# Cross-attention and FFN on one core: a third PSUM bank pair for the second row-maxima job, and another share of the score seeding

**Profile.** The page is one execution under the profiler, slowest core; times in us unless marked ns, Lnnn a source line. Parts: engine busy times, 40 slices in busy tenths (PEclk is TensorE's granted clock), DMA queues, the critical chain, the costliest instruction groups (busy, mean ns, idle before and its releaser), DMA issues.

```text
span 1347.2 us, 20221 instructions
## 1 busy us (share of the span) xinstructions
PE 1307.7 (97%) x7316; PEld 683.9 (51%) x7316; DVE 820.0 (61%) x1084; ACT 916.3 (68%) x1176; POOL 956.3 (71%) x480
## 2 busy tenths in 40 slices
PE   7989999999999999999999999999999979999998
PEld 3334444444444444444444444444444638787876
DVE  5456666666666666676666666666676485454432
ACT  3348878777878787787788778878888653324142
POOL 0008999999999999999999999999999741010100
PEclk9999999999999999999999999999999989999999
DMA  5241112011201121012112111201331220210000
GB/s 161 71 142 49 33 32 65 33 33 33 81 32 37 31 70 33 32 40 66 32 33 65 32 33 33 88 25 41 112 105 45 86 75 9 94 57 22 1 16 16
DMA packets 59733, 70.56 MB, mean 52 GB/s; under 512 B 14321, under 2 KB 42036, under 8 KB 59636
## 3 DMA queue, kind: packets, MB, share of 16 engines
q1 hardware_dynamic: 53780, 64.17, 15.2%
q10 hardware_dynamic: 5856, 5.11, 1.2%
HBM read 51.57 MB, written 17.69 MB: 51 GB/s over the span
## 4 chain that ended last, share of the span: by engine, by line
PE 91%; ACT 3%; DVE 3%; issue 2%; DMA 0%; SPq 0%; ACTq 0%; DVEq 0%
PE ps_o L1493 27%; PE ps_s L1480 21%; PE ps_x L1350 12%; PE ps_x L1587 7%; PE ps_s L1587 4%; PE ps_o L1408 4%; PE ps_s L1559 3%; PE ps_s L1335 2%; PE ps_o L1397 2%; PE ps_o L1399 2%; PE ps_s L1337 2%; PE ps_o L1430 1%; PE ps_x L1355 1%; PE ps_x L1367 1%; ACT prob L910 1%
## 5 line engine op out<-in xcount | busy, mean ns | idle before, releaser
L692 POOL TENSOR_TENSOR acc<-acc,prob 128x1024 f32<-128x1024 f32 x343 | 817.1, 2382 | 60.6 <-ACT prob L910 11.5
L1079 DVE TENSOR_REDUCE mxh<-ps_x 128x2 f32<-128x1024 f32 x374 | 458.5, 1226 | 301.2 <-PE ps_x L1350 297.0
L910 ACT ACTIVATE prob<-ps_s,keybias 128x1024 f32<-128x1024 f32 x416 | 441.3, 1111 | 131.3 <-PE ps_s L1480 128.6
L1493 PE MATMUL ps_o<-prob,vp 128*64 128x512 f32 x1664 | 403.9, 606 | 0.0
L890 ACT ACTIVATE ps_s<-shift 128x512 f32<-128x512 f32 (+1 forms) x400 | 309.3, 814 | 0.0
L1350 PE MATMUL ps_x<-kh,qh 64*128 64x512 f32 x748 | 185.1, 491 | 2.8 <-DVE mxh L1079 1.4
L1493 PEld LDWEIGHTS ps_o<-prob,vp 128*64 128x64 f32 x1664 | 101.1, 136 | 170.6 <-issue 160.7
L1480 PE MATMUL ps_s<-qh,kh 64*128 64x512 f32 x832 | 169.4, 402 | 7.5 <-DVE ps_s L1180 5.7
L1350 PEld LDWEIGHTS ps_x<-kh,qh 64*128 64x128 f32 x748 | 69.7, 183 | 197.2 <-DVE mxh L1079 122.3
L1180 DVE COPY ps_s<-shift 128x512 f32<-128x512 f32 (+1 forms) x216 | 155.7, 724 | 16.7 <-ACT prob L910 16.6
L1480 PE MATMUL ps_s<-ql,kh 64*128 64x512 f32 x832 | 165.1, 391 | 0.0
(11 more groups left out here) (161 smaller groups left out, 1176.2 us busy)
## 6 DMA issues: line engine op xcount, KB each, us to landing
shift<-m_scratch SPq DMA_DIRECT2D x32, 512.0 KB, 3.7
rb<-r_scratch SPq DMA_DIRECT2D x64, 128.0 KB, 3.0
o_scratch<-o_sb SPq DMA_DIRECT2D x32, 256.0 KB, 2.1
otb<-o_scratch SPq DMA_DIRECT2D x4, 2048.0 KB, 8.3
v_scratch<-vsb SPq DMA_DIRECT2D x13, 512.0 KB, 3.2
vp<-v_scratch SPq DMA_DIRECT2D x8, 832.0 KB, 5.1
xs<-in_x SPq DMA_DIRECT2D x4, 512.0 KB, 6.6
xres<-in_x ACTq DMA_DIRECT2D x1, 2048.0 KB, 10.2
```

Source lines behind the costliest of these rows:

```text
L692: gp.tensor_tensor(a, so_far, term, ALU.add).then_inc(sums_p, 1)
L910: act.activation(prob[:, slot(u, s), :, :], ps_s[s % S_BUFS][:, :, :], ACT.Exp, bias=keybias[:, kt:kt + 1], scale=SCALE).then_inc(p_made, 1)
L1079: dve.reduce_max(mxh[:, :, i // MXF, i % MXF], ps[:, :, 0:MXW], AX.X).then_inc(x_free, 1)
L1493: last = pe.matmul(ps_o[qb % 2][rows(g), :], vp[u][:, kt, rows(g)], prob[:, slot(u, s), g, :], start=(kt == 0), stop=(kt == KT - 1))
```

**Old kernel.**

| what | us |
|---|---|
| median of 3 runs | 1351.09 (1351.04 to 1351.2) |
| the profiled execution | 1349.0, span 1347.2 |
| PE busy | 1307.7 (97%) |
| DVE busy | 820.0 (61%) |
| ACT busy | 916.3 (68%) |
| POOL busy | 956.3 (71%) |
| DVE row maximum, ps_x (L1079) | x374, mean 1.226 |
| DVE seed (L1180) | 128x512, mean 0.684 |
| ACT seed (L890) | one head mean 0.601, both heads mean 1.027 |
| POOL add (L692) | x375, mean 2.38; POOL product by 1/sum (L699) mean 1.287 |
| waits of POOL in its timeline from 120 to 1040 us | 12, together 6.98 |

**Task.**

```
x = x + layer_norm(attention(layer_norm(layer_norm(x)), ctx)) * g   # x 2048x256, ctx 1601x192
#   16 heads of 64, q = x@Wq, k,v = ctx@Wkv, one null key: 1602 keys
#   sim = q k^T * 64**-0.5 ; softmax over keys ; @ v ; @ Wout
x = x + ffn(layer_norm(x))                                          # 256 -> 1024 -> 1024 -> 256, +-1 weights
```

**Change tried.** The two `ps_o` banks and the two of `ps_x` become one tensor of four banks, so that a post job can lie in one `ps_x` bank and the idle `ps_o` bank (`ps_m`). It does so in 17 cycles of a pair (13 of the last). In those, VectorE takes the pre job's maximum one head at a time, the head whose bank the post job needs first; the post job waits for that half only, and the spare job waits for the post job's maximum. Apart from that, in all cycles until late in the last pair, VectorE seeds a head of a cycle's second step and ScalarE both heads of the first and the other of the second.

```diff
--- before.py
+++ after.py
@@ -82,6 +82,13 @@
             if x < len(stream):
                 plan[c][where].append((x, stream[x]))
                 x += 1
+    blocked = (7, 20) if last else (7, 20) + tuple(c + 1 for c in K_AT + Q_AT)
+    third = 0
+    for c in range(CYCLES):
+        plan[c]["third"] = None
+        if c not in blocked and plan[c]["post"] and plan[c]["pre"][0][1][2] < MXJ - 1:
+            plan[c]["third"] = third
+            third += 1
     y = 0
     for c in range(CYCLES):
         jobs = []
@@ -100,13 +107,13 @@
             assert x >= len(stream)
             plan[c]["C"].append((x, C_AT.index(c)))
             x += 1
-    return plan, x, y
-
-
-PLAN_FIRST, X_FIRST, Y_FIRST = plan_pair(True, False)
-PLAN, X_PAIR, Y_PAIR = plan_pair(False, False)
-PLAN_LAST, X_LAST, Y_LAST = plan_pair(False, True)
-assert X_FIRST == X_PAIR
+    return plan, x, y, third
+
+
+PLAN_FIRST, X_FIRST, Y_FIRST, THIRD_FIRST = plan_pair(True, False)
+PLAN, X_PAIR, Y_PAIR, THIRD_PAIR = plan_pair(False, False)
+PLAN_LAST, X_LAST, Y_LAST, _ = plan_pair(False, True)
+assert X_FIRST == X_PAIR and THIRD_FIRST == THIRD_PAIR
 
 
 def plan_head():
@@ -149,6 +156,11 @@
     return 1 - ended % 2, ended
 
 
+def third_bank(c):
+
+    return spare_bank(c)[0] if c else 0
+
+
 def y_before(plan, step):
 
     return sum(len(plan[i]["spare"]) for i in range(step // 2 + 1))
@@ -178,7 +190,7 @@
 
     k, odd = divmod(step, 2)
     if k < ALL_BY_VECTOR:
-        return k + 1, 2 * k + 1 + odd
+        return k + odd, 2 * k + 1 + odd
     return ALL_BY_VECTOR + 2 * (k - ALL_BY_VECTOR) + 1 + odd, 2 * ALL_BY_VECTOR
 
 
@@ -351,8 +363,10 @@
 
 
         ps_s = [psum(f"ps_s{r}", [P, 2, 512]) for r in range(S_BUFS)]
-        ps_o = [psum(f"ps_o{r}", [P, 512]) for r in range(2)]
-        ps_x = psum("ps_x", [P, 2, 512])
+        ps_ox = psum("ps_ox", [P, 4, 512])
+        ps_o = [ps_ox[:, 3 * r, :] for r in range(2)]
+        ps_x = ps_ox[:, 1:3, :]
+        ps_m = [ps_ox[:, 2 * r:2 * r + 2, :] for r in range(2)]
         ps_tr = ps_c = [ps_s[0][:, g, :] for g in range(2)]
         ps_v = [ps_s[1][:, g, :] for g in range(2)]
         ps_t = ps_o
@@ -376,7 +390,7 @@
         vh_made, vh_free = sem("vh_made"), sem("vh_free")
         v_stored = [sem(f"v_stored{r}") for r in range(2)]
         ln_stats, ln_var, ln_sd, ln_rs, ln_out = sem("ln_stats"), sem("ln_var"), sem("ln_sd"), sem("ln_rs"), sem("ln_out")
-        x_made, x_free = sem("x_made"), sem("x_free")
+        x_made, x_free, x_half_free = sem("x_made"), sem("x_free"), sem("x_half_free")
         y_job_made, y_job_free = sem("y_job_made"), sem("y_job_free")
         w_loaded = [sem(f"w_loaded{u}") for u in range(2)]
         v_loaded = [sem(f"v_loaded{u}") for u in range(2)]
@@ -425,6 +439,10 @@
             if pair is None:
                 return j
             return X_PAIR * pair[0] + HEAD_X + j
+
+        def post_bank(c, plan):
+
+            return ps_x if plan[c]["third"] is None else ps_m[third_bank(c)]
 
         def head_x(j):
 
@@ -886,7 +904,7 @@
                         act.wait_ge(x_free, HEAD_X)
                     else:
                         act.wait_ge(vh_free, 2 * KT)
-                    heads = slice(0, 2) if s % 2 else slice(1, 2)
+                    heads = slice(1, 2) if s % 2 else slice(0, 2)
                     act.activation(ps_s[s % S_BUFS][:, heads, :], shift[qb % 2][:, heads, :], ACT.Copy).then_inc(seeded_a, 1)
 
             def body(pair, plan, first, last):
@@ -1068,14 +1086,18 @@
                 dve.wait_ge(q_lo, QB * nxt + c + 1)
                 dve.sem_inc(y_job_free, 1)
 
-            def maxima(j, job, pair, ps):
+            def maxima(j, job, pair, ps, halves=None):
 
                 dn, qb, i = job
                 at = x_count(j, pair)
                 if i == 0 and pair is not None or qb:
                     dve.wait_ge(mx_made, blocks(0 if pair is None else pair[0] + dn, qb))
                 dve.wait_ge(x_made, at + 1)
-                if i < MXJ - 1:
+                if halves is not None:
+                    g, h = halves
+                    dve.reduce_max(mxh[:, g, i // MXF, i % MXF:i % MXF + 1], ps[:, g, 0:MXW], AX.X).then_inc(x_half_free, 1)
+                    dve.reduce_max(mxh[:, h, i // MXF, i % MXF:i % MXF + 1], ps[:, h, 0:MXW], AX.X).then_inc(x_free, 1)
+                elif i < MXJ - 1:
                     dve.reduce_max(mxh[:, :, i // MXF, i % MXF], ps[:, :, 0:MXW], AX.X).then_inc(x_free, 1)
                 else:
                     dve.reduce_max(mxh[:, :, :, MXF], ps[:, :, 0:4 * MXR].rearrange("p g (t k) -> p g t k", k=MXR), AX.X).then_inc(x_free, 1)
@@ -1168,14 +1190,14 @@
             def seed(n, c):
 
                 alone = CYCLES * n + c >= ALL_BY_VECTOR
-                for s in (2 * c, 2 * c + 1) if alone else (2 * c,):
+                for s in (2 * c, 2 * c + 1) if alone else (2 * c + 1,):
                     qb, kt = s // KT, s % KT
                     if kt < 2:
                         dve.wait_ge(shift_set[qb], 16 * (n + 1))
                     if n or c:
                         dve.wait_ge(p_made, STEPS * n + s + 1)
                     else:
-                        dve.wait_ge(x_free, HEAD_X)
+                        dve.wait_ge(vh_free, 2 * KT)
                     heads = slice(0, 2) if alone else slice(0, 1)
                     dve.tensor_copy(ps_s[s % S_BUFS][:, heads, :], shift[qb % 2][:, heads, :]).then_inc(seeded_v, 1)
 
@@ -1185,14 +1207,14 @@
                     seed(0, 0)
                 for c in range(CYCLES):
                     for j, job in plan[c]["pre"]:
-                        maxima(j, job, pair, ps_x)
+                        maxima(j, job, pair, ps_x, None if plan[c]["third"] is None else (third_bank(c), 1 - third_bank(c)))
                     for j, job in plan[c - 1]["spare"] if c else []:
                         if job[0] == "K":
                             rest_of_keys(job[2], j, pair)
                         elif job[0] == "Q":
                             rest_of_queries(job[2], j, pair)
                     for j, job in plan[c]["post"]:
-                        maxima(j, job, pair, ps_x)
+                        maxima(j, job, pair, post_bank(c, plan))
                     if c < CYCLES - 1:
                         seed(n, c + 1)
                     elif not last:
@@ -1368,7 +1390,7 @@
                                          start=(k == 0), stop=(k == PAIRS - 1))
                 last.then_inc(x_made, 1)
 
-            def spare(c, j, job, pair):
+            def spare(c, j, job, pair, plan=None):
 
                 at = y_count(j, pair)
                 ps = y_bank(c, j, pair)
@@ -1382,6 +1404,8 @@
                         pe.wait_ge(y_job_free, at - 1)
                 else:
                     pe.wait_ge(y_job_free, at)
+                    if plan[c]["third"] is not None:
+                        pe.wait_ge(x_free, x_count(plan[c]["post"][-1][0] + 1, pair))
                     ended = spare_bank(c)[1]
                     if not (is_first(pair) and ended <= 0):
                         pe.wait_ge(o_copied, QB * pair[0] + ended)
@@ -1473,7 +1497,8 @@
                 qb, kt = s // KT, s % KT
                 qs, ks = slice(qb * QW, (qb + 1) * QW), slice(kt * P, (kt + 1) * P)
                 by_vector, by_scalar = seeds_until(STEPS * n + s)
-                pe.wait_ge(seeded_v, by_vector)
+                if by_vector:
+                    pe.wait_ge(seeded_v, by_vector)
                 pe.wait_ge(seeded_a, by_scalar)
                 for left, right in ((kh[u], qh[u]), (kl[u], qh[u]), (kh[u], ql[u])):
                     for g in range(2):
@@ -1527,8 +1552,17 @@
                     scores(n, u, 2 * c)
                     scores(n, u, 2 * c + 1)
                     for j, job in plan[c]["post"]:
-                        pe.wait_ge(x_free, x_count(j, pair))
-                        maxima(j, job, pair, ps_x)
+                        if plan[c]["third"] is None:
+                            pe.wait_ge(x_free, x_count(j, pair))
+                        else:
+                            pe.wait_ge(x_half_free, THIRD_PAIR * n + plan[c]["third"] + 1)
+                            pe.wait_ge(y_job_free, y_count(y_before(plan, 2 * c - 2), pair))
+                            if c == 0:
+                                if not first:
+                                    pe.wait_ge(o_copied, QB * n - 1)
+                            elif not (first and spare_bank(c)[1] <= 0):
+                                pe.wait_ge(o_copied, QB * n + spare_bank(c)[1])
+                        maxima(j, job, pair, post_bank(c, plan))
                     for j, i in plan[c]["C"]:
                         attn_out_0(i, j)
                     if c:
@@ -1540,7 +1574,7 @@
                         for s in (STEPS - 2, STEPS - 1):
                             values(n - 1, 1 - u, s, plan, pair)
                     for j, job in plan[c]["spare"]:
```

(3 more changed lines are left out.)

**Effect.** About level: a run takes 0.16% less time than it did.

The changed kernel takes 1349.12 us (median of 12 runs, 1345.9 to 1352.61) against 1351.14 us for the one before (12 runs on the same chips): ratio 0.9984, 95% interval 0.9976 to 0.9992. It is 2.0 us faster; 10 were forecast, in a range of 1332 to 1350.

The account below looks back on a forecast made before the run. The prediction took TensorE to set the pace, with GpSimd as second lid. It summed 7 us of removed GpSimd idle and a few of run-ahead to 10 us gained: 1341 us, range 1332 to 1350.

Parts of the forecast that it names:

- the wait of the second row-maxima job: TensorE, after the score matmuls: 0.26 us waiting for VectorE's maximum, removed in 132 cycles, 34 us of TensorE time.
- The two half maxima: VectorE, maximum over the first job: two halves cost some 0.15 us more than one, which VectorE has to spare.
- ScalarE's copy of both heads: ScalarE, next first step: scores wait for a 1.03 us copy instead of 0.60, so plain cycles stay near 4.2 us.
- The 17 to 20 us: Cycles with a spare job, about eight of 17: 2.1 us a pair, perhaps 2.5, 17 to 20 us over eight pairs.
- 7 us of removed GpSimd idle: GpSimd over the whole loop: it idles under 7 us, and removing that idle was counted as 7 us of gain.
- a few of run-ahead: TensorE ahead of GpSimd, about 10 us allowed by eight probability slots and later row sums; a few us counted.
- the right lid, GpSimd: GpSimd, second lid in the attention loop: 125.6 us of adds and products in a pair of 125.7 us.
- this product gates the projection: Last pair's output projection: gated by the block products GpSimd makes; no separate size given.
- A net loss from the new seeds in every cycle (1361 us): ScalarE's longer first copy delays scores 0.05 us in each of 207 cycles, nothing won elsewhere: near 1361 us; slower had 0.12.

**Why the prediction was wrong.**

**The main cause.** The change gained 2.0 us instead of 15 because GpSimd, which adds up the probabilities, was already working almost without a gap, 125.6 us of every 125.7 us pair of heads, and TensorE needs its results. With one GpSimd add of 12 left out per block the changed kernel took 1336.9 us; the kernel before with the same adds left out took 1351.5, no less than with them (1351.9). The largest single place is the output projection of the last pair's first block, which waits for GpSimd's product: with that product two adds earlier the changed kernel took 1343.7 us, 5.4 less. The other 6.8 us down to 1336.9 are not taken apart by a run; with the product placed earlier the trace still shows TensorE waiting 4.9 us, in four waits, for a block's last add, and the changed kernel's shows 4.1 us in three. TensorE did come to the projection 6.2 us earlier (1045.1 instead of 1051.3 us), but waited there 4.16 us, and its next 32 matmuls took 8.83 us instead of 7.17 at a lower clock. What was left at the second projection was 0.34 us in the trace, and 0.9 us at the end.

**Right: what the change frees.** The prediction took the wait of the second row-maxima job at 0.26 us, and the chain shows that job at 0.23 us where it was 0.49. The two half maxima take 0.69 and 0.68 us where one took 1.23, the 0.15 us more that were assumed.

**Right: ScalarE's copy of both heads keeps plain cycles at 4.2 us.** They stayed at 4.18: the 0.26 us went from the job to the score matmuls (1.66 us where they were 1.37). The 17 to 20 us estimated for what is left over, from cycles with a spare job, were near: with the adds left out in both, the change brought 14.6 us, and in ScalarE's timelines (means of five pairs) the cycles with a spare job are 1.6 us shorter in a pair, where 2.1 were reckoned. What the prediction did not do is to price the two halves of the change apart. The third bank with the half maxima alone, without the new seed order and with the GpSimd adds left out, took 1328.3 us, so the new seed order throws away 8.6 us; a plain cycle is 3.9 to 4.0 us without it. With no adds left out that difference does not show (1349.6 without the new seed order against 1349.1 us with it).

**The step that failed: "I expect 7 us of removed GpSimd idle plus a few of run-ahead, 10 us in all."** It named the right lid, GpSimd, and then let both terms past it. First, GpSimd's idle time was not there to be removed. Of the 6.98 us, 4.2 lay before 200 us, at the start of the loop, and the changed kernel has 3.7 there; of the later ones, five of some 0.43 us stay. In all, GpSimd's product for the last pair's first block came 0.56 us earlier (1038.02 instead of 1038.58), not 7. Second, a run-ahead of TensorE is worth nothing at a place where TensorE waits for GpSimd itself. The prediction said that this product gates the projection, and the dates to check it were in the same timeline: product at 1038.6, projection at 1051.3, and between them a store and a load. In the changed kernel that way takes 11.2 us (1038.0 to 1049.3), 7.9 of them the load of 2 MB. So before the change there was only some 1.5 us to win before TensorE would wait for it, an estimate from these dates. TensorE came 6.2 us earlier and waited 4.16, which leaves 2.0; the slower matmuls behind the wait took 1.66 of them. That this place gates the changed kernel is shown by two runs: the product placed two adds earlier brought the changed kernel to 1343.7 us, and did nothing for the kernel before (1351.5).

**The rivals.** A net loss from the new seeds in every cycle (1361 us) did not come: the new seed order alone, with the adds left out, took 1351.9 us against 1351.5 for the kernel before with them left out.

On occupancy, the Trainium skill (Perfetto Trace Analysis, Identifying the Most-Contended Engine) says to optimize first the engine with the highest busy share, and to judge TensorE's headroom by its share of peak and its weight loads' share, not by its matmuls' busy share. In the kernel before, GpSimd (71%) stands above the weight loads (51%), yet there it held nothing: with the adds left out the time stayed (1351.5 against 1351.9 us). The same page (Optimization Strategy) says that the most-contended engine can change over time. The trace agrees: GpSimd, 71% busy over the span, is full in each pair of the attention loop. A share over the whole span does not show that.

**What to carry to other kernels.**

Before pricing a saving on the leading engine, add up the work of every other engine over one turn of the loop. If one is full without holding anything up, the saving ends there; move work off it in the same change. Here, with the third bank and the half maxima alone and the gating product earlier, ten of 28 blocks gave their last add to TensorE at 0.4 us each, and the kernel came out 23.8 us below the one before.

When a lead is to be carried to the end, look for the first place where the leading engine waits for the full one, and compute its slack from two dates of the trace; here one product two adds earlier was worth 5.4 us.

A change of two halves should be run as two. Here the second half, the new seed order, took 8.6 us of the first half's 23.6, which was invisible until GpSimd had room.

**What the runs showed of the hardware.**

The waits of TensorE before the projection cost more than their length. Windows of the changed kernel around the projection, whose matmuls start at 1049.27 (stretch, length, PE busy and matmuls, granted clock, DMA share, GB/s):

```profile
1045.00:1049.00 4.00, 0.12 (x2) 1.00 0.93 353
...
1049.50:1050.00 0.50, 0.50 (x4) 1.00 0.00 0
1050.00:1051.00 1.00, 1.00 (x4) 0.57 0.14 24
1051.00:1052.00 1.00, 1.00 (x4) 0.50 0.01 1
1052.00:1053.00 1.00, 1.00 (x4) 0.50 0.00 0
1053.00:1054.00 1.00, 1.00 (x5) 0.72 0.63 127
1054.00:1055.00 1.00, 1.00 (x7) 1.00 0.90 332
```

Through the 4.16 us without work the granted clock stayed full (2.4 GHz). It fell to half (1.2 GHz) only at about 1050, when the matmuls had been running again for under 1 us, and was full again in 1054. The 32 matmuls take 8.83 us, 1.66 more than the 7.17 that they take at full clock. With the third bank and half maxima alone the wait was 5.65 us, up to 1050.86, and there the clock fell while TensorE still waited; the same matmuls took 9.03 us:

```profile
1046.00:1047.00 1.00, 0.00 (x0) 1.00 1.05 410
...
1048.00:1049.00 1.00, 0.00 (x0) 0.50 0.99 363
...
1053.00:1054.00 1.00, 1.00 (x4) 0.50 0.81 328
1054.00:1055.00 1.00, 1.00 (x5) 0.65 0.17 70
```

A wait of 2.74 us, with the adds left out as well, cost as much (8.83 us). The Trainium skill (TensorE: Matmul & The Clock Gate, What's actually happening) says that an idle TensorE falls to 1.2 GHz and that only activity gives 2.4 GHz back. The trace agrees, in the two levels and in the return while the matmuls run. This surcharge, 1.66 us on a 4.16 us wait, is why the earlier product brought 5.4 us and not 4.2.
